# Attention scores on eight Trainium2 cores: the PSUM bank becomes the inner loop, the contraction slice the outer one

## The chip, the cores and the metric

The kernel runs on all 8 NeuronCores of one Trainium2 chip, one batch element of the input on each, with no exchange between them. The metric is the device time in microseconds of the slowest core. Engines are named as in the profile: PE is TensorE's matmul, PEld its weight load, DVE is VectorE, ACT is ScalarE, POOL is GpSimd, SP is SyncE. PSUM is the memory of 8 banks into which TensorE writes; a bank holds 512 f32 values in each of 128 partitions.

## What is computed

Two layers, each of the form x + s * silu(g), with a layer norm ahead. Layer 0 has a gated linear recurrence for s and an MLP with integer weights for g. Layer 1 has full softmax attention over 2048 positions with one head of width 1024 for s, and a channel mix for g. The change is in the attention:

```python
def _L1_attn_ref(x, W_qkv):
    DIM = 1024
    qkv = jnp.einsum('bnd,ed->bne', x, W_qkv)
    B, N, _ = qkv.shape
    qkv = qkv.reshape(B, N, 3, DIM).transpose(2, 0, 1, 3)
    q, k, v = (qkv[0], qkv[1], qkv[2])
    scale = DIM ** (-0.5)
    attn = jnp.einsum('bnd,bmd->bnm', q * scale, k)
    attn = jax.nn.softmax(attn, axis=-1)
    out = jnp.einsum('bnm,bmd->bnd', attn, v)
    return out
```

## The kernel before, in words

The kernel is written out by hand: each engine has its own queue of instructions in program order, and counting semaphores tie them together. `inc(ins, sem)` raises a semaphore when an instruction is done, `wt(engine, sem, value)` makes an engine wait. VectorE, ScalarE and GpSimd instructions go through a proxy (L131, L145), which makes each one wait for the one before it on its own engine too; this is why most of the profile's rows of these engines name L145.

The stages follow each other: layer norm, recurrence, MLP, layer norm, channel mix, the projections for q, k and v, and last the attention. q is written to DRAM; k lies in SBUF as bf16 at R1 in eight slices of 128 channels by 2048 positions (NCH = 8, T = 2048), v at R0. In the projection of k and v (L827) the loop over the eight slices k is outside, and inside it `sps` runs over two banks.

The attention stage treats 16 tiles (NTI) of 128 queries. A tile needs these steps:

- `at_CD(i)`: the scores of 128 queries by 2048 keys in four PSUM banks, `psc = psf[:, 0:2048]`, 32 matmuls of 128x128 by 128x512 (L941). When a bank is complete, its last matmul raises `s_t`, and VectorE takes the maximum over its 512 keys (`reduce_max` of 128x512 to 128x1). After the fourth, VectorE takes the maximum of the four and multiplies it by the negative scale to give `bias`.
- `at_F(i)`: ScalarE's exponential over all 2048 keys in one instruction, with the sum as a by-product. It waits for `bias`.
- `at_AB(i)`: 16 transposes of the exponentials on TensorE (L911, L916) into `psb`, and one ScalarE copy to SBUF, `attT`.
- `at_E(i)`: the product with v, 32 matmuls (L967) into two banks, `pav = psf[:, 2048:3072]`.
- `at_I(i)`: the reciprocal of the sum, on VectorE.
- `at_GHJ(i)`: ScalarE scales `pav` half by half into `avs` (two instructions of 128x512), TensorE transposes them (four transposes at L1025 and four at L1030), VectorE multiplies by the gate and adds x, and GpSimd's queue writes the result out (L1051). SP's and GpSimd's queues fetch the operands of tile i+2 (L895, L995, L1002).

The tiles are interleaved by hand, in this program order for each i from 0 to 15: AB(i-1), CD(i), E(i-1), F(i), GHJ(i-1), I(i); after the loop AB, E and GHJ of tile 15. So the value matmuls of one tile follow the score matmuls of the next in TensorE's queue, and in ScalarE's queue the exponential of tile i stands ahead of the two scaled copies of tile i-1. In VectorE's queue the reductions of tile i stand ahead of the product and the sum of tile i-1. `at_CD(i)` waits for the exponential of tile i-1 to have read `psc`.

Of the kernel before, what the change touches and what calls it, by code (L numbers as in the profile page):

```python
# [14 lines left out]
D, T, H = 1024, 2048, 3072  # L15
NCH, NHID, NTI = 8, 24, 16
# [6 lines left out]
R1 = 16384  # L23
# [37 lines left out]
def build_program(n_layers=2):  # L61
    nc = bass.Bass("TRN2", target_bir_lowering=False)
    te, ve, se, sy, gp = nc.tensor, nc.vector, nc.scalar, nc.sync, nc.gpsimd
# [25 lines left out]
    BP = es.enter_context(nc.sbuf_tensor("BP", [128, BP_COLS], BF16))  # L89
# [33 lines left out]
    def inc(instr, sem, k=1):  # L123
        instr.then_inc(sem.h, k)
        sem.n += k

    def wt(eng, sem, val=None):
        v = sem.n if val is None else val
        assert v <= sem.n, f"wait {sem.name} {v} > {sem.n}"
        if v > 0:  # L130
            eng.wait_ge(sem.h, v)  # L131
# [22 lines left out]
    with es:  # L154
# [165 lines left out]
        for half in range(2):  # L320
# [8 lines left out]
            for m in range(NHID):  # L329
# [6 lines left out]
                for sp in range(2):  # L336
# [6 lines left out]
                    for k in range(NCH):  # L343
                        lhsT = BP[:, wslot + k * 128: wslot + (k + 1) * 128]
                        rhs = BP[:, R0 + k * T + t0 + sp * 512:
                                 R0 + k * T + t0 + sp * 512 + 512]
                        te.matmul(pg, lhsT, rhs, start=(k == 0), stop=(k == NCH - 1))  # L347
                    wt(te, s_v, q_free[qu])
                    for k in range(NCH):
                        lhsT = BP[:, vslot + k * 128: vslot + (k + 1) * 128]  # L350
                        rhs = BP[:, R0 + k * T + t0 + sp * 512:
                                 R0 + k * T + t0 + sp * 512 + 512]
                        ins = te.matmul(pu, lhsT, rhs, start=(k == 0), stop=(k == NCH - 1))  # L353
# [18 lines left out]
            if half == 0:  # L372
                for o in range(NCH):
# [7 lines left out]
                    for sp in range(2):  # L381
                        for m in range(NHID):
                            lhsT = BP[:, dslot + m * 128: dslot + (m + 1) * 128]
                            hcol = (R1 + m * 1024) if m < 16 else (R2 + (m - 16) * 1024)
                            rhs = BP[:, hcol + sp * 512: hcol + sp * 512 + 512]
                            ins = te.matmul(pd[:, sp * 512: sp * 512 + 512], lhsT, rhs,  # L386
                                            start=(m == 0), stop=(m == NHID - 1))
# [38 lines left out]
            for o in range(NCH):  # L426
# [6 lines left out]
                for sp in range(2):  # L433
                    for m in range(NHID):
                        lhsT = BP[:, dslot + m * 128: dslot + (m + 1) * 128]
                        hcol = (R1 + m * 1024) if m < 16 else (R2 + (m - 16) * 1024)
                        rhs = BP[:, hcol + sp * 512: hcol + sp * 512 + 512]
                        ins = te.matmul(pd[:, sp * 512: sp * 512 + 512], lhsT, rhs,  # L438
                                        start=(m == 0), stop=(m == NHID - 1))
# [17 lines left out]
                for j in range(4):  # L457
# [5 lines left out]
                    for k in range(NCH):  # L463
                        lhsT = BP[:, mslot + k * 128: mslot + (k + 1) * 128]
                        for sps in range(2):
                            rhs = BP[:, R0 + k * T + hh * 1024 + sps * 512:
                                     R0 + k * T + hh * 1024 + sps * 512 + 512]
                            ins = te.matmul(pu_ap[:, sps * 512: sps * 512 + 512],  # L468
                                            lhsT, rhs,
                                            start=(k == 0), stop=(k == NCH - 1))  # L470
# [269 lines left out]
        for o in range(NCH):  # L740
# [5 lines left out]
            for piece in range(2):  # L746
                pv = psf[:, piece * 1024:(piece + 1) * 1024]
                wt(te, s_v, kvfree[piece])
                for k in range(NCH):
                    lhsT = BP[:, wslot + k * 128: wslot + (k + 1) * 128]  # L750
                    for sps in range(2):
                        rhs = BP[:, R0 + k * T + piece * 1024 + sps * 512:
                                 R0 + k * T + piece * 1024 + sps * 512 + 512]
                        ins = te.matmul(pv[:, sps * 512: sps * 512 + 512], lhsT, rhs,  # L754
                                        start=(k == 0), stop=(k == NCH - 1))
                inc(ins, s_t)
                kvdone[piece] = s_t.n
            for hh in range(2):
                pr = psf[:, 2048:3072]
                wt(te, s_s, rp_free)  # L760
                for k in range(NCH):
                    lhsT = BP[:, vslot + k * 128: vslot + (k + 1) * 128]
                    for sps in range(2):
                        rhs = BP[:, R1 + k * T + hh * 1024 + sps * 512:
                                 R1 + k * T + hh * 1024 + sps * 512 + 512]
                        ins = te.matmul(pr[:, sps * 512: sps * 512 + 512], lhsT, rhs,  # L766
                                        start=(k == 0), stop=(k == NCH - 1))
# [44 lines left out]
        for e in range(NCH, 3 * NCH):  # L812
# [5 lines left out]
            for hh in range(2):  # L818
# [3 lines left out]
                for k in range(NCH):  # L822
                    lhsT = BP[:, wslot + k * 128: wslot + (k + 1) * 128]
                    for sps in range(2):
                        rhs = BP[:, R2 + k * T + hh * 1024 + sps * 512:
                                 R2 + k * T + hh * 1024 + sps * 512 + 512]
                        ins = te.matmul(pu_ap[:, sps * 512: sps * 512 + 512], lhsT, rhs,  # L827
                                        start=(k == 0), stop=(k == NCH - 1))
# [25 lines left out]
            for (hh, vtmp, vready) in vdefer:  # L854
# [3 lines left out]
                for tt in range(8):  # L858
                    ins = te.transpose(
                        psb[:, hh * 1024 + tt * 128: hh * 1024 + (tt + 1) * 128],  # L860
                        vtmp[:, tt * 128:(tt + 1) * 128], ident[:])
# [65 lines left out]
        def at_CD(i):  # L927
            par = i % 2
            qt = BP[:, (A_T0 if par == 0 else A_T1):][:, 0:1024]
            psc = psf[:, 0:2048]  # L930
            wt(te, s_qi[par])
            wt(te, s_s, exp_done[0])
            wt(te, s_s, exp_done[1])
            wt(te, s_v, tstate.get(("rm", 0), 0))
            wt(te, s_v, tstate.get(("rm", 1), 0))
            mxp = FP[:, F_MISC + par * 8 + 4: F_MISC + par * 8 + 8]
            for sps in range(4):
                for k in range(NCH):
                    lhsT = qt[:, k * 128:(k + 1) * 128]
                    rhs = BP[:, R1 + k * T + sps * 512: R1 + k * T + sps * 512 + 512]  # L940
                    ins = te.matmul(psc[:, sps * 512: sps * 512 + 512], lhsT, rhs,  # L941
                                    start=(k == 0), stop=(k == NCH - 1))
                inc(ins, s_t)
                wt(ve, s_t)
                vx.reduce_max(mxp[:, sps:sps + 1],
                              psc[:, sps * 512:(sps + 1) * 512], axis=AX.X)
            qt_free[par] = s_t.n
            mx = FP[:, F_MISC + par * 8: F_MISC + par * 8 + 1]
            bias = FP[:, F_MISC + par * 8 + 1: F_MISC + par * 8 + 2]
            wt(ve, s_s, mx_free[par])  # L950
            vx.reduce_max(mx, mxp, axis=AX.X)
            vx.tensor_scalar(bias, mx, -QSCALE, None, ALU.mult)
            tstate[("rm", par)] = s_v.n
# [114 lines left out]
        for i in range(NTI):  # L1068
            if i >= 1:
                at_AB(i - 1)  # L1070
            at_CD(i)
            if i >= 1:
                at_E(i - 1)
            at_F(i)
            if i >= 1:
                at_GHJ(i - 1)
            at_I(i)
# [60 lines left out]
```

## Time and profile before

| | us |
|---|---|
| median of the runs shown (2) | 1551.99 |
| lowest and highest | 1551.26, 1552.71 |
| the profiled execution, as timed | 1553.09 |
| its span on the slowest core (core 1) | 1552.0 |
| spans of the eight cores | 1537.3 to 1552.0 |
| start of the first score matmul to the end | 1247.2 to 1552.0 |

The span is the time from the first to the last instruction of a core in the profiled execution. Times in the rows are counted from the span's start. Busy time of an engine is not time on the path: the chain that ended last is followed back from the last instruction, each step to what released it. Matmuls are pipelined, so one of 128x512 is shown with some 380 ns while the next starts sooner.

### The profile page before, as it was taken

The page shows a single profiled execution, that of the slowest core. Times are in us where ns is not written, and L with a number is a line of the kernel's source. Part 1 is how long each engine was busy: PE and PEld are TensorE (multiplying, and loading weights), DVE is VectorE, ACT ScalarE, POOL GpSimd, SP SyncE. Part 2 cuts the span into 40 slices and gives each one's busy share as a digit, 9 for nine tenths or more (in the row PEclk, how much of TensorE's full clock was granted, in tenths as well). Part 3 has the DMA queues.
Part 4 walks back from the last instruction along what each step waited for, and adds up shares of the span by engine and source line. Part 5 has one row for each costly group of instructions (what it writes and reads, how often), then busy time and mean ns, then how long its engine had stood idle before and what let it go on. Part 6 is the DMA issues. An engine that isn't in the chain of part 4 may idle for free.

```text
span 1552.0 us, 16796 instructions; the slowest of 8 cores (1537.3 to 1552.0 us)
## 1 busy us (share of the span) xinstructions
PE 1280.3 (82%) x6016; PEld 576.1 (37%) x6016; DVE 503.1 (32%) x543; ACT 375.4 (24%) x420; POOL 140.6 (9%) x236
## 2 busy tenths in 40 slices
PE   0587889999999999997145778889899879888986
PEld 0133334444444444443012333333344434444443
DVE  0623231001112136455387742123232123332232
ACT  1222311011111133332212444222201222223222
POOL 0010011011111100001000000000000101111111
PEclk9798999999999999999567999899999999999998
DMA  8333334245544545643623333523222303333322
GB/s 178 92 71 54 55 58 79 41 76 102 81 77 73 122 109 117 162 138 66 170 91 102 89 75 62 166 55 74 62 35 35 68 15 87 103 89 89 82 76 61
DMA packets 74161, 133.30 MB, mean 86 GB/s; under 512 B 23904, under 2 KB 32096, under 8 KB 72032
## 3 DMA queue, kind: packets, MB, share of 16 engines
q0 software_dynamic: 32384, 77.61, 28.6%
q1 hardware_dynamic: 33632, 42.03, 8.1%
q10 hardware_dynamic: 8064, 12.59, 2.3%
q8 instruction: 50, 0.82, 0.2%
q14 instruction: 31, 0.25, 0.1%
HBM read 159.47 MB, written 29.36 MB: 122 GB/s over the span
## 4 chain that ended last, share of the span: by engine, by line
PE 71%; DVE 15%; ACT 6%; DMA 4%; issue 3%; DVEq 0%; SPq 0%; ACTq 0%; POOL 0%; POOLq 0%
PE psf L347 10%; PE psf L353 10%; DVE BP L145 8%; PE psf L941 8%; PE psf L827 7%; PE psf L967 7%; PE psf L468 7%; DVE FP L145 7%; PE psf L386 5%; PE psf L438 5%; ACT BP L145 4%; PE psf L754 2%; PE psf L766 2%; PE psf L675 2%; PE psf L210 1%
## 5 line engine op out<-in xcount | busy, mean ns | idle before, releaser
L145 ACT ACTIVATE BP<-psf 128x512 bf16<-128x512 f32 (+1 forms) x208 | 144.7, 696 | 636.1 <-PE psf L353 304.6
L347 PE MATMUL psf<-BP 128*128 128x512 bf16 x768 | 186.8, 387 | 30.0 <-DVE BP L145 27.7
L145 DVE TENSOR_TENSOR BP<-BP,psf 128x512 bf16<-128x512 bf16 x96 | 65.9, 687 | 367.6 <-ACT BP L145 366.8
L353 PE MATMUL psf<-BP 128*128 128x512 bf16 x768 | 183.6, 382 | 0.0
L210 PE MATMUL psf<-BP,ones 128*128 128x512 bf16 x64 | 33.8, 529 | 115.1 <-ACT BP L145 104.6
L347 PEld LDWEIGHTS psf<-BP 128*128 128x128 bf16 x768 | 75.4, 99 | 125.4 <-issue 39.0
L941 PE MATMUL psf<-BP 128*128 128x512 bf16 x512 | 120.2, 395 | 1.4 <-DVE BP L145 1.2
L827 PE MATMUL psf<-BP 128*128 128x512 bf16 x512 | 114.7, 386 | 3.8 <-DVE FP L145 3.8
L967 PE MATMUL psf<-BP 128*128 128x512 bf16 x512 | 115.3, 384 | 2.3 <-ACT BP L145 2.3
L468 PE MATMUL psf<-BP 128*128 128x512 bf16 x512 | 111.8, 379 | 0.0
L353 PEld LDWEIGHTS psf<-BP 128*128 128x128 bf16 x768 | 75.9, 99 | 93.5 <-issue 5.0
L145 ACT ACTIVATE BP<-psf,FP 128x512 bf16<-128x512 f32 (+1 forms) x48 | 53.5, 1114 | 155.2 <-DVE FP L145 105.4
L438 PE MATMUL psf<-BP 128*128 128x512 bf16 x384 | 84.2, 379 | 1.9 <-DVE BP L145 1.9
L386 PE MATMUL psf<-BP 128*128 128x512 bf16 x384 | 83.0, 379 | 1.8 <-DVE BP L145 1.8
L603 PE MATMUL psf<-BP 128*128 128x512 bf16 x256 | 60.5, 398 | 28.9 <-ACT BP L145 28.5
L145 DVE TENSOR_TENSOR FP<-FP 128x2048 f32<-128x2048 f32 (+2 forms) x44 | 77.4, 1759 | 12.1 <-ACT FP L145 7.7
L941 PEld LDWEIGHTS psf<-BP 128*128 128x128 bf16 x512 | 50.8, 101 | 65.0 <-issue 11.3
L827 PEld LDWEIGHTS psf<-BP 128*128 128x128 bf16 x512 | 50.4, 99 | 65.0 <-issue 8.2
L675 PE MATMUL psf<-BP 128*128 128x512 bf16 x256 | 60.4, 394 | 17.0 <-ACT BP L145 9.7
L967 PEld LDWEIGHTS psf<-BP 128*128 128x128 bf16 x512 | 50.5, 99 | 64.3 <-issue 5.4
L468 PEld LDWEIGHTS psf<-BP 128*128 128x128 bf16 x512 | 50.1, 98 | 60.4
L145 DVE TENSOR_REDUCE FP<-psf 128x1 f32<-128x512 f32 x64 | 44.2, 691 | 79.5 <-PE psf L941 79.5
(67 smaller groups left out, 1055.2 us busy)
## 6 DMA issues: line engine op xcount, KB each, us to landing
BP<-wg POOLq DMA_DIRECT2D x48, 256.0 KB, 3.7
BP<-wu POOLq DMA_DIRECT2D x48, 256.0 KB, 4.5
BP<-wd POOLq DMA_DIRECT2D x16, 768.0 KB, 8.1
FP<-xt SPq DMA_DIRECT2D x32, 256.0 KB, 7.6
FP<-xt SPq DMA_DIRECT2D x8, 1024.0 KB, 9.4
x1s<-FP SPq DMA_DIRECT2D x8, 1024.0 KB, 7.3
FP<-x1s SPq DMA_DIRECT2D x32, 256.0 KB, 5.8
FP<-x1s POOLq DMA_DIRECT2D x16, 512.0 KB, 6.7
```

Of the source, the lines that this page charges most:

```text
L145: ins = fn(*a, **k)
L210: te.matmul(psx, ones[:], xb0f[:, c * 512:(c + 1) * 512], start=(c == 0), stop=(c == NCH - 1))
L347: te.matmul(pg, lhsT, rhs, start=(k == 0), stop=(k == NCH - 1))
L353: ins = te.matmul(pu, lhsT, rhs, start=(k == 0), stop=(k == NCH - 1))
L386: ins = te.matmul(pd[:, sp * 512: sp * 512 + 512], lhsT, rhs, start=(m == 0), stop=(m == NHID - 1))
L438: ins = te.matmul(pd[:, sp * 512: sp * 512 + 512], lhsT, rhs, start=(m == 0), stop=(m == NHID - 1))
L468: ins = te.matmul(pu_ap[:, sps * 512: sps * 512 + 512], lhsT, rhs, start=(k == 0), stop=(k == NCH - 1))
L603: ins = te.matmul(pq, lhsT, rhs, start=(c == 0), stop=(c == NCH - 1))
L675: ins = te.matmul(pu, lhsT, rhs, start=(k == 0), stop=(k == NCH - 1))
L827: ins = te.matmul(pu_ap[:, sps * 512: sps * 512 + 512], lhsT, rhs, start=(k == 0), stop=(k == NCH - 1))
L941: ins = te.matmul(psc[:, sps * 512: sps * 512 + 512], lhsT, rhs, start=(k == 0), stop=(k == NCH - 1))
L967: ins = te.matmul(pav[:, sps * 512: sps * 512 + 512], lhsT, rhs, start=(tt == 0), stop=(tt == NTI - 1))
```

## The change

In `at_CD` the two loops change places, and the last of the eight slices is written out separately. Before: for each bank, eight matmuls over k, then the semaphore and the reduction of this bank. After: for k = 0 to 6, one matmul into each of the four banks; then for k = 7 one matmul into each bank, each followed by the semaphore and the reduction. The 32 matmuls have the same operands, and four consecutive ones now have the same `lhsT`. The four accumulations are open at the same time, each in its own bank. The waits ahead of the block and all that follows it are the same.

```diff
             mxp = FP[:, F_MISC + par * 8 + 4: F_MISC + par * 8 + 8]
+            for k in range(NCH - 1):
+                lhsT = qt[:, k * 128:(k + 1) * 128]
+                for sps in range(4):
+                    rhs = BP[:, R1 + k * T + sps * 512: R1 + k * T + sps * 512 + 512]
+                    te.matmul(psc[:, sps * 512: sps * 512 + 512], lhsT, rhs,
+                              start=(k == 0), stop=False)
+            k = NCH - 1
+            lhsT = qt[:, k * 128:(k + 1) * 128]
             for sps in range(4):
-                for k in range(NCH):
-                    lhsT = qt[:, k * 128:(k + 1) * 128]
-                    rhs = BP[:, R1 + k * T + sps * 512: R1 + k * T + sps * 512 + 512]
-                    ins = te.matmul(psc[:, sps * 512: sps * 512 + 512], lhsT, rhs,
-                                    start=(k == 0), stop=(k == NCH - 1))
+                rhs = BP[:, R1 + k * T + sps * 512: R1 + k * T + sps * 512 + 512]
+                ins = te.matmul(psc[:, sps * 512: sps * 512 + 512], lhsT, rhs,
+                                start=False, stop=True)
                 inc(ins, s_t)
                 wt(ve, s_t)
                 vx.reduce_max(mxp[:, sps:sps + 1],
```

## Rows read from the trace of the kernel before

**Rows 1.** The page: its first line, and the shares of the chain that ended last.
```profile
span 1552.0 us, 16796 instructions; the slowest of 8 cores (1537.3 to 1552.0 us)
...
PE 71%; DVE 15%; ACT 6%; DMA 4%; issue 3%; DVEq 0%; SPq 0%; ACTq 0%; POOL 0%; POOLq 0%
```

**Rows 2.** The chain in order of time, attention stage: start us, us, what.
```profile
1279.15 8.70 PE psf L941 x32
...
1315.85 7.01 PE psf L941 x32
1322.86 6.92 PE psf L967 x32
...
1329.92 0.70 ACT BP L145
...
1331.24 0.02 DVEq L131
1331.26 0.05 issue
...
1460.12 8.69 PE psf L941 x32
```

**Rows 3.** Timeline of one tile: start us, us, engine, instruction, idle before it and its releaser.
```profile
1315.79 7.07 PE L941 MATMUL psf<-BP 128*128 128x512 bf16 x32
...
1322.69 7.07 PE L967 MATMUL psf<-BP 128*128 128x512 bf16 x32
...
1323.03 0.69 DVE L145 TENSOR_REDUCE FP<-psf 128x1 f32<-128x512 f32 x1 [1.03 <-PE psf L941]
1323.83 0.16 DVE L145 TENSOR_REDUCE FP<-FP 128x1 f32<-128x4 f32 x1
1324.09 0.15 DVE L145 TENSOR_SCALAR FP<-FP 128x1 f32<-128x1 f32 x1
1324.45 1.97 ACT L145 ACTIVATE BP<-psf,FP 128x2048 bf16<-128x2048 f32 x1 [6.51 <-DVE FP L145]
...
1326.60 0.69 ACT L145 ACTIVATE BP<-psf,FP 128x512 bf16<-128x512 f32 x1
...
1329.60 0.39 PE L1025 MATMUL psb<-ident,BP 128*128 128x128 bf16 x4
1329.92 0.69 ACT L145 ACTIVATE BP<-psf,FP 128x512 bf16<-128x512 f32 x1 [2.63 <-PE psf L967]
...
1330.75 0.38 PE L1030 MATMUL psb<-ident,BP 128*128 128x128 bf16 x4 [0.76 <-ACT BP L145]
```

**Rows 4.** The stage ahead: L827's loads (page), a block (timeline), its engines (windows).
```profile
L827 PEld LDWEIGHTS psf<-BP 128*128 128x128 bf16 x512 | 50.4, 99 | 65.0 <-issue 8.2
...
1210.07 7.07 PE L827 MATMUL psf<-BP 128*128 128x512 bf16 x32
...
core 1: us, PE busy (x) PEld busy (x) DVE busy (x) ACT busy (x) POOL busy (x), PEclk, DMA share, GB/s
1175.00:1247.00 72.00, 63.26 (x383) 32.05 (x380) 12.04 (x17) 16.38 (x16) 7.24 (x11) 1.00 0.25 48
```

**Rows 5.** Timeline of the first tile, which has none before it.
```profile
1254.46 0.69 DVE L145 TENSOR_REDUCE FP<-psf 128x1 f32<-128x512 f32 x1 [1.03 <-PE psf L941]
1255.25 0.16 DVE L145 TENSOR_REDUCE FP<-FP 128x1 f32<-128x4 f32 x1
...
1255.80 1.28 ACT L145 ACT_TABLE_LOAD   x1 [10.67 <-DVE FP L145]
...
1259.41 1.01 PE L911 MATMUL psb<-ident,BP 128*128 128x128 bf16 x8 [5.12 <-ACT BP L145]
```

**Rows 6.** Waits of the attention stage: total us, times, longest us.
```profile
ACT BP L145 <- PE psf L967: 45.5, 16, 6.3
```

**Rows 7.** Windows around the second and third score blocks; columns as in rows 4.
```profile
1254.30:1261.30 7.00, 1.89 (x17) 1.84 (x18) 1.16 (x4) 3.34 (x3) 0.00 (x0) 0.81 0.16 37
1261.30:1268.65 7.35, 7.35 (x33) 3.23 (x32) 2.07 (x3) 1.88 (x1) 0.00 (x0) 0.95 0.00 0
1279.15:1281.00 1.85, 1.85 (x5) 0.65 (x6) 0.74 (x2) 1.70 (x1) 0.69 (x1) 0.50 0.03 9
```

## Prediction of the time after

> **What bounds the kernel now.** I read the page first: the profiled execution spans 1552.0 us on the slowest core, the cores lie between 1537.3 and that, and 71% of the chain that ended last is TensorE [rows 1]. The median of the runs shown is 1551.99 us, so a sum made on the span needs no correction. Then I took the chain of waits for the stage that the change touches. It begins at 1247.2 us and works through 16 query tiles. For an ordinary tile the chain has four kinds of piece: 32 score matmuls (L941) in 7.01 us, 32 value matmuls (L967) in 6.92 us, one ScalarE copy of the second half of the value result in 0.70 us, and some 2.9 us of transposes and one VectorE product, which the diff leaves alone [rows 2]. The maxima of the scores and the exponential stand nowhere on it. Four of the 15 tiles after the first look the same but for a longer score block, 8.59 to 8.70 us (the first and the last of them are shown).
>
> So the path of an ordinary tile is TensorE streaming, and the reductions live in the shade of it. The timeline of one tile shows how deep that shade is [rows 3]: the last of the four score reductions starts at 1323.03, when the value matmuls have been running since 1322.69; the maximum of the four maxima starts at 1323.83, the bias at 1324.09, the exponential at 1324.45, and ScalarE copies the first half of the value result at 1326.60. The next thing ScalarE has to do is the second half, at 1329.92, and the bracket says that it sat idle 2.63 us waiting for the value matmuls. That idle time is the slack on which everything below hangs.
>
> **The change, part by part.** The same 32 score matmuls are issued, with the four PSUM banks in the inner loop and the eight slices of the contraction in the outer one. None is added or removed. There are three possible effects.
>
> *The pace of the matmuls.* Before, 32 of them occupy from 1315.79 to 1322.69, 6.90 us or 216 ns each [rows 3]. The stage ahead of this one has a loop of the new kind: L827 holds a weight slice for two banks in turn, and its 32 matmuls also take 7.07 us from first start to last end, the same as L941's [rows 3, 4]. So alternating banks costs nothing there. Could four matmuls on one weight slice save weight loads? L827 repeats each slice and still has 512 loads for its 512 matmuls [rows 4], each matmul has its own. And the loads lie beside the matmuls: a score block of 7.01 us against a value block of 6.92 leaves 0.09 us a tile, 1.4 us in 16 tiles, as the most that any saving there could bring. I take 0; the bounds are 0 and -1.4 us.
>
> *When the reductions can start.* Before, bank 0 is complete after 8 matmuls, and three of the four reductions run while later banks are being filled. After, each bank is completed by one of the last four matmuls. The last bank is complete when it was before. Bank 0 is complete three matmuls earlier, 3 x 0.216 = 0.65 us. The reductions then go back to back. Consecutive VectorE instructions of this kind start 0.80 us apart (1323.03 to 1323.83 [rows 3]). So the fourth starts 3 x 0.80 - 0.65 = 1.75 us later than now. Each of the three later reductions has two waits ahead of it that are already satisfied; the first tile's spacing is 0.79 us [rows 5], and if each took the 0.07 us that a satisfied wait takes elsewhere in that queue (0.02 + 0.05 at 1331.24 [rows 2]), three would bring the shift to 1.96 us. I take 1.75 us, since both rows read nearly the same.
>
> *Who waits for it.* In VectorE's queue behind the reductions stand the maximum, the bias, and then the previous tile's product, which needs transposes that start only at 1330.75 [rows 3], so it isn't touched. In ScalarE's queue behind the exponential stand the two copies. In the tile shown, the exponential goes from 1324.45 to 1326.20 and the first copy from 1326.60 to 1328.35, ending about 1329.04. The transposes L1025 that need it start at 1329.60, since the value matmuls are in the way until then: 0.5 us to spare. The second copy needs ScalarE at 1329.92: 2.63 - 1.75 = 0.88 us to spare. All 16 waits of this kind sum to 45.5 us, the longest being 6.3 (the last value block, which has no score block ahead of it) [rows 6]; the other 15 have (45.5 - 6.3) / 15 = 2.61 us each, so they are all like the one shown. TensorE's next score block waits for the exponential and for the bias, both several microseconds old by then. SP's and POOL's queues wait for the end of the score block and for the product, which keep their times. So tiles 1 to 15 cost 0.
>
> Tile 0 is the exception. There is no previous tile, so no value block covers it. TensorE finishes its scores, the last reduction starts at 1254.46, the table load at 1255.80, and the first transposes wait for the exponential until 1259.41, 5.12 us idle [rows 5]. Here the whole 1.75 us is on the path, once.
>
> Sum: 1552.0 + 1.75 + 15 x 0 + 0 = 1553.7 us (0.1% more).
>
> *What the longer idle time does to the clock.* TensorE's granted clock was 0.81 over the stretch from 1254.3 to 1261.3 and 0.95 over the second score block [rows 7]; that block took 7.35 us, with part of it at the lower level (1.2 GHz). With 1.75 us more idle ahead of it, it may run longer at that level. The dearest block of the stage took 8.70 us, with a stretch at 0.50 [rows 2, 7], the cheapest 7.01. So this is worth between 7.01 - 7.35 = -0.34 and 8.70 - 7.35 = +1.35 us. I take 0. Later blocks fall by chance on the long form: 4 of the 14 after the second one, at 1.69 us more each. One more or one fewer is the scatter I allow.
>
> **Rivals.**
>
> *The clock of the second block.* As above, it comes out in the long form: 1553.7 + 1.35 = 1555.1 us, and with one more long block later 1556.7. For it speaks that the idle time grows from 5.1 to 6.9 us; against it, that the low stretch ends when it ends, wherever the block starts.
>
> *The weight loads fall away after all,* as four matmuls in a row name one slice. Then 16 x 0.09 = 1.4 us come back: 1552.3 us. L827's count of loads speaks against it [rows 4].
>
> *The cover gives out (slower).* The place is ScalarE's queue: a late exponential pushes the two copies past the end of the value block, and the transposes behind them. It decides from a shift of 2.63 us, that is when the reductions stand (2.63 + 0.65) / 3 = 1.09 us apart instead of 0.80. Were none of it hidden, it would cost 1.75 us in all 16 tiles, 28 us: 1580 us. To cost 2% (31 us) with the cover as it is, the shift must be 2.63 + 31 / 15 = 4.7 us, so 1.8 us between reductions of 0.69. Nothing near it is in the trace. A rule of the Trainium skill points this way (Perfetto Trace Analysis, Matmuls): independent matmul groups should rotate through banks so that the evacuation of one overlaps the next group's matmuls. The new order gives that overlap up inside the score block; by the rule the 1580 us would be the figure, and by the rows the evacuation overlaps the value block instead.
>
> *The clock suffers in every block (slower).* If cycling through banks made each score block a long one, the 11 blocks that are short now (10 of the 14, and the second one, nearly) would take 1.69 us more each: 18.6 us, 1572 us. Over all 16 at the lower level throughout, 6.9 us more each, it would be 110 us. Against it, L827 alternates banks at a granted clock of 1.00 over 72 us [rows 4]. The Trainium skill describes such a case (TensorE: Matmul & The Clock Gate, A second HAM failure mode: psum-queue depth-cycling): matmuls of 512 columns that cycle through banks with small idle times between groups let the clock fall and rise again. The trace disagrees for two banks; four in turn no run here shows.
>
> **How the numbers follow.** My forecast, 1553.7 us, gets 0.66; the second block's clock 0.16; the weight loads 0.08; the cover 0.05; the clock in every block 0.05. The first three lie between 1552.3 and 1556.7. With one long block fewer or more (1.7 us) on the slowest core, and the runs shown within 0.7 us of their median, the range is 1549.5 to 1558.5 us, which leaves out the last two cases and a little of the first. A difference under 2% (31 us) is what measurement can't tell from no change here. Only the last two cases can come near it, and only in their extreme forms: slower 0.02. Nothing in the trace yields 31 us of gain, as the touched blocks already stream; I leave 0.01 for faster, and 0.97 for same.
>
> **What would show it.** In the profile after: the score matmuls still 512 with 512 loads, and a block of 7.0 us; four reductions about 0.80 us apart, the first starting shortly before the value block; ScalarE's idle time before the second copy 0.9 us instead of 2.63, and its wait for the value matmuls some 26 us less in total; the wait of the first transposes (L911) 6.9 us instead of 5.1. The forecast would be wrong if the idle time before the second copy is gone, if score blocks of 8.7 us become the rule, if the reductions take clearly more than 0.69 us when back to back, or if a block falls below 6.9 us.

## The result, and the profile after

The changed kernel takes 1555.89 us (median of 31 runs) against 1551.32 us for the kernel before, measured beside it. The ratio is 1.0028, with a 95% interval of 1.002 to 1.0036: 3.1 to 5.6 us more, 4.3 us in the middle. The medians count every run, also those in which the cores of one die ran at a lower granted clock and over 1% longer; the ratio leaves those out. The forecast was 1.75 us more, 1553.7 us, with a range of 1549.5 to 1558.5. So the time is the same within 2%, as forecast, the sign was right, and the size was too small by 1.3 to 3.8 us. The profile shows where about 1 us of that is.

The page of the changed kernel: its first line and the shares of the chain, to set beside [rows 1].

```profile
span 1557.8 us, 16796 instructions; the slowest of 8 cores (1542.3 to 1557.8 us)
...
PE 71%; DVE 15%; ACT 5%; DMA 4%; issue 3%; DVEq 0%; SPq 0%; ACTq 0%; POOL 0%; POOLq 0%
```

Groups of instructions over the attention stage (busy us, mean ns): the matmuls of the first seven slices are now L941, those of the last slice L947, and the value matmuls L973.

```profile
L941 PEld LDWEIGHTS psf<-BP 128*128 128x128 bf16 x448 | 44.7, 102 | 58.1 <-issue 12.3
...
L145 DVE TENSOR_REDUCE FP<-psf 128x1 f32<-128x512 f32 x64 | 44.2, 691 | 108.1 <-PE psf L947 103.1
...
L947 PEld LDWEIGHTS psf<-BP 128*128 128x128 bf16 x64 | 6.3, 98 | 7.5
```

There are 448 + 64 = 512 weight loads, as many as before, and a reduction still takes 691 ns, now next to its neighbours and while TensorE writes other banks.

The chain in order of time, on core 3, answers [rows 2].

```profile
1265.86 7.32 PE psf L941 x28
1273.18 0.86 PE psf L947 x4
1274.04 6.92 PE psf L973 x32
1284.54 6.15 PE psf L941 x28
1290.68 0.86 PE psf L947 x4
1291.55 6.92 PE psf L973 x32
...
1539.54 9.66 PE psf L973 x32
```

An ordinary score block is 6.15 + 0.86 = 7.01 us, as before, and neither reductions nor exponentials are on the chain of the tiles after the first. The second score block, 7.32 + 0.86 = 8.18 us, was one of 7.38 before, and the last value block, 9.66 us, one of 9.24. The chain of the kernel before has on core 1:

```profile
1261.28 7.38 PE psf L941 x32
...
1534.19 9.24 PE psf L967 x32
```

The timeline of a tile on core 3 answers [rows 3]. Its score block is a long one (7.83 + 0.86 us), which doesn't bear on what is read here: ScalarE's idle time before the second copy is 0.90 us behind the short blocks too.

```profile
1327.22 1.03 PE L947 MATMUL psf<-BP 128*128 128x512 bf16 x4
1327.77 3.08 DVE L145 TENSOR_REDUCE FP<-psf 128x1 f32<-128x512 f32 x4 [7.38 <-PE psf L947]
...
1328.08 7.07 PE L973 MATMUL psf<-BP 128*128 128x512 bf16 x32
...
1331.57 1.97 ACT L145 ACTIVATE BP<-psf,FP 128x2048 bf16<-128x2048 f32 x1 [9.94 <-DVE FP L145]
...
1333.72 0.69 ACT L145 ACTIVATE BP<-psf,FP 128x512 bf16<-128x512 f32 x1
...
1334.99 0.39 PE L1031 MATMUL psb<-ident,BP 128*128 128x128 bf16 x4
1335.30 0.69 ACT L145 ACTIVATE BP<-psf,FP 128x512 bf16<-128x512 f32 x1 [0.90 <-PE psf L973]
...
1336.13 0.38 PE L1036 MATMUL psb<-ident,BP 128*128 128x128 bf16 x4 [0.76 <-ACT BP L145]
```

The first reduction starts 0.31 us before the value block and the four take 3.08 us together. The exponential stands 1331.57 - 1328.08 = 3.49 us behind the start of the value block, where it was 1324.45 - 1322.69 = 1.76: 1.73 us later. ScalarE's idle time ahead of the second copy fell from 2.63 to 0.90 us, and the transposes behind it wait the same 0.76 us as before. L1036 follows the start of the value block by 8.05 us; it was 8.06.

The timeline of the first tile on core 3, to set beside [rows 5].

```profile
1256.66 3.07 DVE L145 TENSOR_REDUCE FP<-psf 128x1 f32<-128x512 f32 x4 [6.98 <-PE psf L947]
...
1260.39 1.28 ACT L145 ACT_TABLE_LOAD   x1 [12.43 <-DVE FP L145]
...
1264.00 1.01 PE L911 MATMUL psb<-ident,BP 128*128 128x128 bf16 x8 [6.86 <-ACT BP L145]
```

TensorE waits 6.86 us for the first exponentials instead of 5.12: 1.74 us.

Windows of core 3, the columns as in [rows 4]: the wait and transposes ahead of the second score block, and this block. They answer the first two of [rows 7].

```profile
1256.50:1265.90 9.40, 2.54 (x20) 1.94 (x19) 3.24 (x7) 3.34 (x3) 0.00 (x0) 0.77 0.13 29
1265.90:1274.10 8.20, 8.20 (x34) 3.43 (x33) 0.53 (x1) 1.88 (x1) 0.00 (x0) 0.85 0.00 0
```

The block ran at a mean clock of 0.85 where it had 0.95, and took 8.20 us where it had 7.35. How far the low stretch reaches into the block is seen when the block is cut in two. Before, on core 1:

```profile
1261.07:1262.10 1.03, 1.03 (x5) 0.44 (x4) 0.00 (x0) 0.67 (x1) 0.00 (x0) 0.50 0.00 0
1262.10:1268.49 6.39, 6.39 (x31) 2.84 (x29) 2.07 (x3) 1.20 (x1) 0.00 (x0) 1.00 0.00 0
```

After, on core 3:

```profile
1265.65:1268.30 2.65, 2.65 (x9) 0.97 (x8) 0.00 (x0) 1.88 (x1) 0.00 (x0) 0.50 0.00 0
1268.30:1273.88 5.58, 5.58 (x28) 2.51 (x26) 0.31 (x1) 0.00 (x0) 0.00 (x0) 1.00 0.00 0
```

The clock is at the lower level for the first 1.03 us of the block before and for the first 2.65 us after.

**A closer measure.** The slowest core of an execution differs by several microseconds from one to the next, mostly in the stages ahead. Below, *stage* is the span of a core minus the start of its first score matmul, so it holds only what the change touches. It is good to some 0.05 us, since the spans are given to 0.1. There are two kinds of core: the first score block takes 7.07 us from first start to last end, or 8.5 to 8.75 us, when part of it runs at the lower clock. A *long* block is one of the third to the sixteenth score blocks with more than 8 us.

| kernel | stage, first block short (cores) | first block long (cores) | mean of 8 | long blocks a core |
|---|---|---|---|---|
| before | 304.78 to 304.79 (4) | 306.54 to 306.91 (4) | 305.75 | 4 |
| after | 306.52 to 307.73 (4) | 309.55 to 309.77 (4) | 308.49 | 4 |
| e1, new order in tile 0 only | 306.47, 307.68 (2) | 309.59 to 309.76 (6) | 309.03 | 4 |
| e2, new order in later tiles only | 304.86 to 307.36 (3) | 306.49 to 306.61 (5) | 306.37 | 4, once 5 |
| e3, after, wait filled | 305.80 to 307.60 (5) | 306.78 to 306.84 (3) | 306.67 | 4 or 5 |
| e4, before, wait filled | 303.17 to 305.79 (5) | 303.34 to 303.61 (3) | 304.15 | 3 to 5 |
| e5, one more reduction | 307.67 to 307.92 (3) | 309.81 to 310.17 (5) | 309.16 | 4 |
| e6, four more reductions | 369.93 to 370.65 (4) | 371.91 to 372.71 (4) | 371.19 | 11 to 14 |
| e7, before, late transposes | 261.35 to 261.42 (3) | 263.03 to 263.27 (5) | 262.48 | 0 |
| e8, after, late transposes | 263.92 to 264.03 (3) | 265.60 to 266.11 (5) | 265.17 | 0 |
| e10, e7 with both ends filled | 257.11 to 257.18 (4) | 258.62 to 258.80 (4) | 257.94 | 0 |

The four cores with a short first block agree to a hundredth in the kernel before, and spread by 1.2 us after.

The change costs 2.74 us of stage on the mean. Core 3 of after and core 1 of before are of one kind, 307.73 against 304.78, 2.95 us more, and it can be laid out: 1.74 us of wait in tile 0, 0.80 us in the second score block (8.18 for 7.38), 0.42 us in the last value block (9.66 for 9.24). Core 0 of after, whose second block takes 7.61 us and whose last value block 9.26 us, nearly as on the cores of before, has 306.52: 1.74 us more, the wait alone. Between the two ends, from the end of the second score block to the start of the last value block, every core takes 265.2 to 265.8 us before and 265.4 to 265.8 us after.

### The profile page after: what moved, and what is told of

Its sections match the earlier page's. It is cut to its first block, busy times and chain, and to the rows that moved or that the text cites. A ratio compares the mean times of both kernels' runs of the same rounds, so it can differ in the third digit from the quotient of the medians.

```text
span 1557.8 us, 16796 instructions; the slowest of 8 cores (1542.3 to 1557.8 us)
## 1 busy us (share of the span) xinstructions
PE 1283.9 (82%) x6016; PEld 576.0 (37%) x6016; DVE 503.2 (32%) x543; ACT 375.5 (24%) x420; POOL 140.6 (9%) x236
## 4 chain that ended last, share of the span: by engine, by line
PE 71%; DVE 15%; ACT 5%; DMA 4%; issue 3%; DVEq 0%; SPq 0%; ACTq 0%; POOL 0%; POOLq 0%
PE psf L347 10%; PE psf L353 10%; DVE BP L145 8%; PE psf L827 7%; PE psf L973 7%; PE psf L468 7%; PE psf L941 7%; DVE FP L145 7%; PE psf L386 5%; PE psf L438 5%; ACT BP L145 4%; PE psf L754 2%; PE psf L766 2%; PE psf L675 1%; PE psf L210 1%
## 5 line engine op out<-in xcount | busy, mean ns | idle before, releaser
L347 PE MATMUL psf<-BP 128*128 128x512 bf16 x768 | 188.0, 389 | 31.1 <-DVE BP L145 27.3
L353 PE MATMUL psf<-BP 128*128 128x512 bf16 x768 | 183.7, 382 | 0.0
L347 PEld LDWEIGHTS psf<-BP 128*128 128x128 bf16 x768 | 74.8, 99 | 130.1 <-issue 48.8
L827 PE MATMUL psf<-BP 128*128 128x512 bf16 x512 | 114.7, 386 | 3.8 <-DVE FP L145 3.8
L973 PE MATMUL psf<-BP 128*128 128x512 bf16 x512 | 115.7, 385 | 2.3 <-ACT BP L145 2.3
L468 PE MATMUL psf<-BP 128*128 128x512 bf16 x512 | 111.8, 379 | 0.0
L353 PEld LDWEIGHTS psf<-BP 128*128 128x128 bf16 x768 | 75.9, 99 | 93.5 <-issue 5.0
L941 PE MATMUL psf<-BP 128*128 128x512 bf16 x448 | 107.3, 400 | 1.4 <-DVE BP L145 1.3
L438 PE MATMUL psf<-BP 128*128 128x512 bf16 x384 | 84.2, 379 | 1.9 <-DVE BP L145 1.9
L386 PE MATMUL psf<-BP 128*128 128x512 bf16 x384 | 83.0, 379 | 1.8 <-DVE BP L145 1.8
L603 PE MATMUL psf<-BP 128*128 128x512 bf16 x256 | 60.5, 397 | 28.2 <-ACT BP L145 27.7
L973 PEld LDWEIGHTS psf<-BP 128*128 128x128 bf16 x512 | 50.6, 99 | 64.6 <-issue 6.0
L827 PEld LDWEIGHTS psf<-BP 128*128 128x128 bf16 x512 | 50.4, 99 | 64.9 <-issue 8.1
L468 PEld LDWEIGHTS psf<-BP 128*128 128x128 bf16 x512 | 50.1, 98 | 60.4
L675 PE MATMUL psf<-BP 128*128 128x512 bf16 x256 | 58.4, 386 | 14.2 <-ACT BP L145 7.0
L766 PE MATMUL psf<-BP 128*128 128x512 bf16 x256 | 59.3, 385 | 12.3 <-ACT BP L145 12.3
```

What stands on the lines that cost most here:

```text
L603: ins = te.matmul(pq, lhsT, rhs, start=(c == 0), stop=(c == NCH - 1))
L941: te.matmul(psc[:, sps * 512: sps * 512 + 512], lhsT, rhs, start=(k == 0), stop=False)
L973: ins = te.matmul(pav[:, sps * 512: sps * 512 + 512], lhsT, rhs, start=(tt == 0), stop=(tt == NTI - 1))
```

## The experiments

Theory A: the whole price is in tile 0, the only one without a value block over its reductions, 1.75 us as a wait and about 1 us as low clock behind it. The rivals are B, a cost in every tile, and C, that the part above 1.75 us isn't the clock's.

### The new order in tile 0 only, and in the later tiles only (e1, e2)

```diff
+            if i == 0:        # e1; "if i > 0:" in e2
+                (the new order)
+            else:
+                (the old order)
```

> The new order in tile 0 only, the old one in tiles 1 to 15. Theory A (the price is in tile 0: 1.75 us of wait and about 1 us of low clock after it): the attention stage, from the first score matmul to the end, takes as long as with the change, on average over the cores 308.5 us against 305.75 before, and the whole time is 2.7 us or somewhat more above the kernel before. Rival B (the order costs something in every tile): the time stays within 1 us of the kernel before plus 1.75 us, and most of the 4 us of the changed kernel are missing.

> The old order in tile 0, the new one in tiles 1 to 15. Theory A (all later tiles are covered by the value matmuls): 0 us against the kernel before, within 1 us, a stage of 305.75 us on average over the cores; ScalarE's idle time before the second copy of the value result 0.9 us as in the changed kernel. Rival B: 1.5 to 3 us more than before.

The whole times say little: ratios of 0.9995 (0.9939 to 1.005) and 0.9978 (0.9926 to 1.0031). The stages decide. e1 is after to within 0.1 us for each kind of core (309.59 to 309.76 against 309.55 to 309.77; 307.68 against 307.48 to 307.73), and one core of after and one of e1 escape the clock's part (306.52, 306.47). e1's mean is 0.5 us higher because six of its cores are of the long kind and not four. e2 is before for the long kind (306.49 to 306.61 against 306.54 to 306.91), and 304.86 on one of its three short ones. The other two are dearer, 305.94 with a second block of 8.36 us, 307.36 with a fifth long block. Its mean is 0.62 us over before, of which one more core of the long kind makes 0.2. So the dear second block isn't bound to the new order in tile 0, but comes more often with it: 14 of the 16 cores of after and e1 have a second block of more than 8.2 us, and 1 of the 16 cores of before and e2. The chain of e2 on core 7, the cheapest one:

```profile
1247.04 7.08 PE psf L959 x32
1261.10 6.53 PE psf L942 x28
1267.62 0.86 PE psf L948 x4
1268.48 6.92 PE psf L985 x32
```

The first block (L959, old order) is followed by a second one of 6.53 + 0.86 = 7.39 us in the new order, as dear as the 7.38 of the old order in that place. So the order inside a block isn't what makes it long; what stands ahead of it is. Rival B is out: 15 tiles in the new order cost nothing outside the scatter of the clock.

### The wait of tile 0 filled with matmuls (e3, e4)

```diff
             qt_free[par] = s_t.n
+            if i == 0:
+                for _f in range(28):      # 20 in e4, on the kernel before
+                    te.matmul(psf[:, 2048:2560], BP[:, R1:R1 + 128],
+                              BP[:, R1:R1 + 512], start=True, stop=True)
```

> The changed kernel with 28 matmuls of no use behind the score block of tile 0, some 6.05 us of the 6.86 us in which TensorE waits for the exponential. Theory A (the part above 1.75 us is low clock after that wait): the second score block takes 7.07 us from first start to last end on every core instead of 8.2 to 8.6, and the stage is 1.75 us longer than that of e4_before_filled. Rival C (the part above 1.75 us has nothing to do with the clock in tile 1): second block and stage are as in the changed kernel, and the stage is 2.7 us longer than that of e4_before_filled.

> The kernel before with 20 matmuls of no use behind the score block of tile 0, some 4.3 us of the 5.12 us of TensorE's wait. Theory A: the second score block takes 7.07 us instead of 7.6 to 7.8, so the stage is 0.5 to 0.7 us shorter than 305.75 us; the whole time is the same as before within 1 us. Rival C: the stage is 305.75 us.

The timeline of e3 on core 7; L956 are the matmuls of no use, L941 and L947 the second score block.

```profile
1251.66 6.21 PE L956 MATMUL psf<-BP 128*128 128x512 bf16 x28
...
1258.69 0.61 PE L911 MATMUL psb<-ident,BP 128*128 128x128 bf16 x8 [0.82 <-ACT BP L145]
...
1259.58 6.21 PE L941 MATMUL psf<-BP 128*128 128x512 bf16 x28
```

With work in the wait, the second block takes 7.07 or 7.08 us on all eight cores of e3 (8.28 to 8.65 on seven of after), and on those of e4 (7.55 to 8.06 in before); two cores of e4 show 6.85 us because the record of the block's first matmul is missing. Each of the two groups of eight transposes ahead of it takes 0.61 us instead of 1.01. So theory A holds for this part, and rival C falls. The whole times are 1553.98 us for e3, a ratio of 0.9983 (0.994 to 1.0027) to the kernel before, and 1554.17 us for e4, 0.9964 (0.9919 to 1.001); neither can be told from 1.

The difference between the two kernels with the wait filled should then be 1.75 us. From the start of the first score block to the start of the second it is that: 14.82 us on the five cores of e3 with a short first block, and 13.08 or 13.09 us on those four of e4 that have all records, 1.74 us. Over the whole stage, cores that are alike in everything else (short first block, four long ones, last value block 9.75 to 9.94 us) have 305.80 to 306.03 in e3 and 303.97 and 304.02 in e4: 1.9 us. The means differ by 2.52, of which three more long blocks in eight cores (34 against 31) make 3 x 1.69 / 8 = 0.63.

What doesn't fit theory A's wording: the last value block was expected to be left alone. It takes 9.19 to 9.86 us in e3 and 8.78 to 9.98 in e4, whatever was done to tile 0. It is behind a wait of its own (2.33 us for ScalarE's copy), and comes out dear or cheap from core to core; what decides it was not tested. In after it was 9.6 to 9.8 us on seven cores, in before 9.1 to 9.3 on six. The 0.4 us it adds is thus no fixed price of the change.

### How deep the cover is (e5, e6)

```diff
             qt_free[par] = s_t.n
             ...
+            for _r in range(1):           # 4 in e6
+                vx.reduce_max(mxp[:, 3:4], psc[:, 1536:2048], axis=AX.X)
             wt(ve, s_s, mx_free[par])
```

> The changed kernel with a fifth reduction of 128x512 behind the four (of the last bank again), in all 16 tiles. By the working of the cover: the exponential starts 0.80 us later, 2.55 us later than in the kernel before, still inside the 2.61 us of ScalarE's idle time. So tiles 1 to 15 cost nothing, ScalarE's idle time before the second copy falls from 0.9 to 0.1 us, and tile 0 costs 0.8 us: a stage of 309.3 us on average over the cores against 308.5 with the change. Rival (the cover is already used up by other waits): 0.8 us in every tile, a stage of some 321 us.

> The changed kernel with four more reductions in every tile. The exponential starts 1.75 + 3.19 = 4.94 us later than in the kernel before. By the working of the cover, 4.94 - 2.61 = 2.33 us of it come through in each of 15 tiles, 35 us, and 3.2 us more in tile 0: a stage of 308.5 + 38 = 347 us and a time near 1594 us. If the cover is deeper than 2.61 us (a late exponential pushes nothing), the stage stays near 312 us; if every reduction counted in full it would be 308.5 + 16 x 3.19 = 360 us.

e5 and e6 were executed once each, for the profile: 1556.08 and 1618.13 us, without an interval. e5 came out at 309.16 us of stage, against 309.3 expected. The timeline of a tile on its core 6:

```profile
1325.34 3.87 DVE L145 TENSOR_REDUCE FP<-psf 128x1 f32<-128x512 f32 x5 [7.26 <-PE psf L947]
...
1325.65 7.07 PE L975 MATMUL psf<-BP 128*128 128x512 bf16 x32
...
1332.09 1.47 ACT L145 ACTIVATE BP<-psf,FP 128x512 bf16<-128x512 f32 x2
...
1333.03 0.38 PE L1033 MATMUL psb<-ident,BP 128*128 128x128 bf16 x4 [0.31 <-ACT BP L145]
1333.70 0.38 PE L1038 MATMUL psb<-ident,BP 128*128 128x128 bf16 x4 [0.29 <-ACT BP L145]
```

ScalarE now does its two copies in one go (x2, 1.47 us, no idle time between them), the cover is used to the last tenth, and L1038 still follows the start of the value block by 1333.70 - 1325.65 = 8.05 us.

e6 crosses the edge. A tile on its core 5:

```profile
1354.31 6.25 DVE L145 TENSOR_REDUCE FP<-psf 128x1 f32<-128x512 f32 x8 [8.43 <-PE psf L947]
...
1354.62 7.07 PE L975 MATMUL psf<-BP 128*128 128x512 bf16 x32
...
1364.38 0.58 PE L1033 MATMUL psb<-ident,BP 128*128 128x128 bf16 x4 [2.69 <-ACT BP L145]
1365.05 0.58 PE L1038 MATMUL psb<-ident,BP 128*128 128x128 bf16 x4
```

L1038 follows by 10.43 us, 2.38 more than 8.05; expected were 2.33. But the stage is 371.2 us and not 347. The missing 24 us are for the most part the clock's: TensorE now stands still 2.69 us ahead of L1033, where it had no wait, and 11 to 14 of the 14 later score blocks are long instead of 4. Some exceed the usual long form (the one that starts at 1345.23 takes 9.6 us to 1354.79). On the six cores with complete records, what the 14 blocks take above 7.07 us sums to 25.7 to 26.2 us, where it is 6.5 to 6.7 us in after: 19 to 20 of the 24 us. Besides, some groups of four transposes take 0.58 us instead of 0.38. Core 5 has a mean granted clock of 0.85 from 1270 to 1590 us:

```profile
1270.00:1590.00 320.00, 261.01 (x1275) 124.58 (x1273) 123.49 (x190) 77.76 (x74) 36.95 (x42) 0.85 0.26 68
```

Core 3 of after has 0.97 from 1275 to 1530 us:

```profile
1275.00:1530.00 255.00, 227.43 (x1244) 109.77 (x1243) 81.39 (x131) 74.34 (x70) 36.95 (x42) 0.97 0.34 86
```

So past the edge of the cover, a microsecond of worked-out wait cost 62.7 / 38 = 1.65 us here.

### The wait that is on the path taken away (e7, e8)

The ordinary tile's chain holds, between two blocks of matmuls, a ScalarE copy, a transpose, a VectorE product and another transpose, each waiting for the one before. e7 splits `at_GHJ` of the kernel before: ScalarE's copies stay (`at_G`), and the transposes with the product, the sum and the stores (`at_H`) go behind the score block of two tiles later. The load of the queries stays with `at_G`. e8 does the same to the changed kernel.

```diff
             at_CD(i)
+            if i >= 2:
+                at_H(i - 2)
             if i >= 1:
                 at_E(i - 1)
             at_F(i)
             if i >= 1:
-                at_GHJ(i - 1)
+                at_G(i - 1)
             at_I(i)
         at_AB(NTI - 1)
+        at_H(NTI - 2)
         at_E(NTI - 1)
-        at_GHJ(NTI - 1)
+        at_G(NTI - 1)
+        at_H(NTI - 1)
```

> The kernel before, with the transposes of a tile's value result (and the product and sum behind them) moved from behind its value matmuls to behind the score matmuls of the tile after next. What the path holds between value block and next score block, 3.5 us of which 1.35 us are 24 transposes at their own pace, loses its waits for ScalarE's copy (0.9 us) and for VectorE's product (1.2 us). Theory: 15 x 2.1 = 31 us less, and as TensorE no longer stands still there, the four long score blocks become short, 6 us less: a stage of 269 us, a time of 1515 us. Rival: TensorE then waits elsewhere, for the copy of the transposed exponentials or for the value banks, and the gain is under 10 us.

> The same move of the transposes on the changed kernel. If the new order of the score matmuls costs only in tile 0, the stage is 1.75 to 2.9 us longer than that of e7_before_late_transposes; if the reductions at the end of the block stand in the way of the later product, which now has its place right behind them in VectorE's queue, each tile costs up to 1.75 us more and the stage is up to 28 us longer.

e7 takes 1508.13 us, a ratio of 0.9698 (0.9658 to 0.9739). Its chain on core 5:

```profile
1302.36 0.45 PE psb L911 x8
1302.80 0.45 PE psb L916 x8
1303.25 6.91 PE psf L941 x32
1310.16 0.22 PE psb L1032 x4
1310.38 0.22 PE psb L1037 x4
1310.60 6.91 PE psf L967 x32
```

There is nothing but TensorE on it. A tile takes 15.15 us (6.91 + 6.91 + 2 x 0.45 + 2 x 0.22, and rounding) instead of 17.51 (from one ordinary score block of before, at 1298.34, to the next, at 1315.85), 15 x 2.36 = 35 us, and no later score block is long, 4 x 1.69 = 7 us; together 42 of the 43.3 us of stage. The expectation had 37: the waits were worth 2.36 us a tile and not 2.1. The rival, a wait elsewhere and a gain under 10 us, is out.

e8 takes 1511.72 us (0.9721, 0.9682 to 0.976), and its stage is 2.69 us longer than e7's: 263.92 to 264.03 against 261.35 to 261.42, and 265.60 to 266.11 against 263.03 to 263.27. That is the price of the new order as in the kernels without the move (2.74), though VectorE's product now stands right behind the reductions. From the end of the second score block to the start of the last value block, the part with nothing but later tiles, e8 takes 222.62 us on all eight cores and e7 222.83 to 222.98. The per-tile rival is out a second time, here without long blocks in the way.

### Both ends of the stage filled as well (e10)

The kernel of e7 with an exponential of one column ahead of tile 0, which draws ScalarE's table load forward, 14 matmuls of no use in tile 0's wait, and 8 behind the last `at_AB`.

```diff
+        sx.activation(CB[:, 42:43], CB[:, 40:41], AF.Exp)
         pf_upd_tile(0, 0)
...
         at_AB(NTI - 1)
+        for _f in range(8):
+            te.matmul(psf[:, 0:512], BP[:, R1:R1 + 128],
+                      BP[:, R1:R1 + 512], start=True, stop=True)
         at_H(NTI - 2)
```

> The kernel of e7 with three additions for the two ends of the stage that nothing covers: ScalarE's table load drawn ahead of tile 0 by an exponential of one column, 14 matmuls of no use in tile 0's wait and 8 in the last tile's. Theory: 1.28 us for the table load; with TensorE busy, the second score block becomes 7.07 us instead of 7.7 (0.6 us) and the last value block about 7.1 us instead of 8.45 (1.3 us), together some 3 us: a stage of 259.3 us against 262.5, a time of 1505 us. Rival (the wait sets the clock only together with what follows): 1.28 us, a stage of 261.2 us.

1503.93 us, a ratio of 0.9697 (0.968 to 0.9715): by the ratios not to be told from e7, by the stage 4.5 us shorter, where 3 were expected. The last value block takes 7.07 us on all cores (8.34 to 8.54 in e7), 1.3 us; the second score block 7.07 where its records are complete (7.58 to 7.81), 0.6 us; the table load 1.28 us, gone from the path:

```profile
1243.36 1.28 ACT L145 ACT_TABLE_LOAD   x1
...
1256.31 0.61 PE L911 MATMUL psb<-ident,BP 128*128 128x128 bf16 x8 [0.83 <-ACT BP L145]
```

Of the rest, 0.8 us is in the two groups of eight transposes behind the wait, 0.61 us each instead of 1.01, which the expectation left out, and 0.2 us comes from one core fewer of the long kind. This version is 3% faster than the kernel before.

## Why the prediction came out as it did

*The pace of the matmuls* (taken at 0): right. 7.01 us a block, 512 loads, and the trace of the projections had said so. Four banks in turn run at full pace: between the second score block and the last value block, e8 with the new order takes no longer than e7 with the old one (222.62 us against 222.83 to 222.98).

*When the reductions can start* (1.75 us): right. The exponential came 1.73 us later, the spacing was that of 0.80 us (3.08 us for four), and a satisfied wait ahead of each added nothing.

*Who waits for it* (0 in tiles 1 to 15, 1.75 in tile 0): right, and e5 and e6 measured the edge of the cover. 0.90 us were left of it, 0.88 were predicted; one more reduction still fitted in, four more came through with 2.38 us a tile where 2.33 were worked out. The total of ScalarE's waits for the value matmuls did not fall by 26 us as forecast. It is 31.9 us with 17 entries, one of them a wait of 10.2 us that belongs to an exponential; without it the other 16 have 21.7, so 23.8 less than before. The prediction took the entries other than the longest for 15 equal ones; two of the 16 belong to the last value block (6.28 and 2.66 us before, 6.70 and 2.66 after), and no score reduction stands ahead of those.

*What the longer idle time does to the clock* (taken at 0 between -0.34 and +1.35): this is the term that was mis-sized. It measured +0.8 us on core 3, and the second block took 8.28 to 8.65 us from first start to last end on seven of eight cores, against 7.55 to 8.06 before. The argument against it, that the low stretch ends when it ends, wherever the block starts, was wrong: it reached 1.03 us into the block on core 1 before and 2.65 us on core 3 after, though the block starts later. In e3 and e4 the low stretch is gone once TensorE is kept busy, so it hangs on what TensorE did ahead of the block. The rival with a chance of 0.16 (1555.1, or 1556.7 us) was the better forecast than the likeliest one, if partly by luck: its 1.35 us for this block measured 0.8, and the 0.4 us of the last value block stands in no term of the prediction.

*The sum.* 1.75 us plus the clock's 0.8 and 0.4 make the 2.7 to 2.95 us of stage. The whole time rose by 3.1 to 5.6. The lowest value of this interval and the stage nearly meet; whether the rest is something else stays open. The time is that of the slowest of eight cores, and which kind of first block it had in each run can't be seen outside the profiled ones. The mean of the eight spans, known for every run, rose by less: its median is 1546.8 us for the changed kernel and 1544.7, 1544.8 and 1545.1 us for the kernel before in the three sets of runs beside the experiments, with the same sort of runs left out, so 1.7 to 2.1 us. These sets were not measured beside the changed kernel, but they suggest that a part of the rise is the slowest core's alone.

*The other rivals.* The loads did not fall away. The cover did not give out, but its price past the edge was set too low in the prediction (15 x the excess): e6 shows 1.65 times as much, since the wait pulls the clock down as well. The clock did not suffer in every block: there are 4 long ones a core with one bank at a time and 4 with four in turn. The Trainium skill describes small idle times between groups of matmuls that cycle through banks (TensorE: Matmul & The Clock Gate, A second HAM failure mode: psum-queue depth-cycling). This trace agrees as to what stands between the blocks and shows nothing of the cycling: e7 removed TensorE's waits there, and with them every long block, at a granted clock of 0.99 over the following stretch of core 5 against 0.97 on core 1 of before. e7 also cut the 3.5 us between value and score block to the 0.9 us of 16 transposes, so whether the waits alone or the whole stretch without matmuls of 512 columns made blocks long is not separated:

```profile
1262.00:1490.00 228.00, 225.77 (x1308) 113.34 (x1307) 83.43 (x134) 79.63 (x75) 36.96 (x42) 0.99 0.37 96
```

(Window 1262 to 1490 us of e7, columns as in [rows 4].)

And the Trainium skill's rule that groups should rotate through banks so that the evacuation of one overlaps the matmuls of the next (Perfetto Trace Analysis, Matmuls) is borne out by the one tile that has no other matmuls to overlap with: 1.74 us. In the other 15 the value matmuls give the overlap, and the rule costs nothing to break.

## What to carry to other kernels

When an edit delays a step that is not on the path, read the idle time of the engine behind it, in the row of the instruction that must not slip: here a bracket of 2.63 us told that a delay of 2.55 us would be free, and that one of 4.94 would cost 2.33 (it cost 2.38). Then look for the first and the last turn of the loop, where the cover is missing. And cost a longer stand of TensorE at more than its length, because the matmuls behind it can run at the lower clock; filling the wait with matmuls of no use took that part back.

## What the runs showed of the hardware that was not expected

- TensorE's standing still cost more than its time: 62.7 us for 38 us of added waits (e6), with 11 to 14 long score blocks a core instead of 4, and 0.58 us for four transposes instead of 0.38.
- 28 matmuls of no use in a wait of 6.86 us left nothing of the low clock behind it: the second block took 7.07 or 7.08 us on all eight cores instead of 8.28 to 8.65 on seven.
- Short stands suffice to lower it at times: behind the 3.5 us between value and score block, in which 24 transposes ran and no single wait was longer than 1.5 us, 4 of 14 blocks were long by 1.69 us each. With the transposes back to back, 16 in 0.9 us, and no waits (e7) there was none.
